# Two late pairs that multiply out four memory heads and fetch four

## The chip, the cores and the metric

One core of a Trainium2 chip runs the whole program. The metric is the device time of one execution in microseconds. DVE is VectorE, ACT is ScalarE, POOL is GpSimd, PE is TensorE and SP is SyncE.

## What is computed

Five residual blocks on 16 images give an output of 16 x 64 x 64 numbers. The change touches the third, a product-key memory with 8 heads, each with its own table of 4096 rows of keys and values:

```python
scores, idx = jax.lax.top_k(sim, PK_TOPK)            # 16 best of 64 keys, for each of two halves
index = (idx0[..., :, None] + idx1[..., None, :])    # 16 x 16 candidate rows
final_scores, pk_idx = jax.lax.top_k(score, FINAL_TOPK)
kv_scores = jax.nn.softmax(final_scores, axis=-1)
k = jnp.einsum('bnhk,bnhkd->bnhd', kv_scores, keys_table[ind])
v = jnp.einsum('bnhk,bnhkd->bnhd', kv_scores, values_table[ind])
```

A causal attention over the tokens of each image, with these k and v per token and head, follows. Since the weight of a row is known from the two key scores, a head's sum over 16 picked rows can also be had as a product of a token-by-4096 weight matrix, zero but for the picks, with the whole table.

## The kernel before

The work runs in pairs of images: 16 images, 8 pairs (p = 0 to 7), each pair 128 tokens, one per partition. A pair passes five parts, each written as a generator on every engine that has a share in it, and each `yield` ends a step. *f*, front: pool attention over the image windows (from `xw` and `xT`, the two layouts of the pair's image), the layer norms, the first attention and the scores of the 8 memory heads against their product keys. *s*, search: on DVE, the 16 best picks of each head (`best`, lookups at L1321 to L1324, `last_pick`), which end in `idx_stage` (row numbers) and `w_of` (softmax weights). *r*, rows: for heads 0 to 5 POOL fetches the 16 picked rows of each token from the table in device memory by indirect DMAs, 128 rows of 512 bytes at a time (L528), and PE sums them by weight (`take`, L699). *d*, dense: for heads 6 and 7 nothing is fetched. The weight of every one of the 4096 rows is made on the fly and the head's whole table, resident in `table_live`, is multiplied. *b*, back: the memory attention, the second attention, the routed feed-forward and the store.

**Fetching.** A pair has 96 indirect DMAs in 6 chunks of 16, each of two half chunks of 8. The buffer `gath` holds 3 chunks; POOL waits (`s_gu`) until PE has taken the half chunk three chunks back, and at a pair's start for the indices (`s_idx`), which it copies to `idx_live` (L512). DVE writes the indices of pair p (L1345) only after POOL has copied those of p - 1. DVE spreads the weights into `w_live` (L1403) in two instructions a pair, each for 3 chunks and each after PE has taken the 3 before. PE turns the sums in two halves (`turn_sums`), and ACT copies them to `kv` (`copy_turned`, `s_kvc`).

**Dense.** A head has 8 pieces of 512 table rows. For each, DVE makes the scores (L1425, `dense_s`, three buffers), ACT takes the exponential (L1130, `dense_e`, one buffer), DVE masks and weights (L1416), PE turns the piece (L885, into one bank), ACT copies it (`dense_t`, one buffer, L916) and PE multiplies four 128-row blocks of the table (L873) into a bank that sums over the head. After the last piece ACT copies the heads to `kv` (L1144, `s_kvd`). The second scores-and-values step of back waits for `s_kvc` and `s_kvd` of its pair.

**Loads.** SP loads the next pair's `xw` and `xT` when the pool sums of the pair before are done (`s_ya`, PE L594). It loads the table of head 6 after pair 0's image; ACT loads that of head 7 later, since the first search uses that buffer as room. The function `load_table` does both.

**Order.** PE, ACT and DVE work in order, and the interleaving of the five parts is written out: `PE_ORDER`, `ACT_ORDER` and `DVE_ORDER` are strings of letters, and each letter runs the next step of that part, for pair after pair (`in_order`). An engine that waits in one step holds up all that stands behind it in its string. POOL has gathers only.

## Time and profile before

| what | value |
|---|---|
| time, median of 3 runs | 1184.84 us (1184.54 to 1185.67) |
| profiled execution: time, span | 1186.64 us, 1184.8 us |
| mean granted TensorE clock | 0.739 of full speed |
| gathers issued on POOL | 768 |
| first wait of POOL, for the first indices | 98.4 us |

A span runs from the first instruction to the last; the execution's time has a little more around it. Busy time of an engine leaves out semaphore, register and DMA-issuing instructions. L numbers are lines of the kernel; a helper's line (L916, a copy) stands for many places, and then the tile tells which. Buffers' names are the program's.

### The profile page before, as it was taken

Reading aid. Unit: us, or ns where it says so; the run is one execution under the profiler, and the core shown is the slowest. Engines: PE = TensorE matmul, PEld = TensorE weight load, DVE = VectorE, ACT = ScalarE, POOL = GpSimd, SP = SyncE. Lnnn points to the kernel's source line nnn. Section 1 sums busy time; section 2 is a strip of 40 time slices with the busy share of each in tenths; the row PEclk is TensorE's granted clock in tenths of the full one; section 3 lists DMA queues with packets and bytes.
Section 4 is the critical chain, followed back from the end, with each engine's and each line's share of the span. In section 5 each row is a group of like instructions: output and inputs, shape, how many; then the busy total and the mean of one; then the engine's idle time right before and its main releaser. Section 6 shows DMA issues by size and latency. Waiting matters only on the chain.

```text
span 1184.8 us, 18565 instructions
## 1 busy us (share of the span) xinstructions
PE 800.3 (68%) x6088; PEld 594.6 (50%) x6088; DVE 828.0 (70%) x3169; ACT 444.1 (37%) x1316; POOL 782.7 (66%) x781
## 2 busy tenths in 40 slices
PE   3463775776777768676778768767786577885163
PEld 2342454555566555564556555545465456653142
DVE  3389699699738995599648994699758976543024
ACT  0311322333533335433353335423543364562042
POOL 0004777777777777777777777777777777777600
PEclk9656567776757867876687867967788688895555
DMA  9303512411511511124212421121111111112100
GB/s 337 142 1 122 171 52 69 167 51 49 194 51 49 192 52 51 50 53 149 92 49 53 178 66 50 49 53 46 52 50 51 50 50 51 51 51 55 45 0 2
DMA packets 31792, 93.26 MB, mean 79 GB/s; under 512 B 13904, under 2 KB 13904, under 8 KB 28368
## 3 DMA queue, kind: packets, MB, share of 16 engines
q0 software_dynamic: 24576, 50.38, 15.6%
q1 hardware_dynamic: 4496, 35.65, 7.8%
q10 hardware_dynamic: 2624, 6.04, 1.5%
q8 instruction: 49, 0.80, 0.3%
q14 instruction: 47, 0.39, 0.1%
HBM read 91.76 MB, written 0.26 MB: 78 GB/s over the span
## 4 chain that ended last, share of the span: by engine, by line
POOL 37%; DVE 26%; PE 15%; issue 14%; ACT 5%; DMA 2%; DVEq 0%; POOLq 0%; SPq 0%; ACTq 0%
POOL gath L528 37%; DVE dense_s L1425 2%; DVE dense_s L1416 2%; DVE fidx L1324 1%; PE front L661 1%; DMA gath<-in_table,idx_live 1%; PE front L556 1%; ACT sp L1079 1%; PE back L807 1%; DVE sims L1323 1%; PE front L873 1%; DVE sims L1321 1%; PE sums L699 1%; DMA xw<-in_xw 1%; PE front L561 1%
## 5 line engine op out<-in xcount | busy, mean ns | idle before, releaser
L528 POOL DMA_INDIRECT gath<-in_table,idx_live x768 | 780.0, 1016 | 238.6 <-issue 228.5
L873 PE MATMUL front<-dense_t,table_live 128*128 128x128 f32 x1024 | 172.8, 321 | 54.3 <-ACT dense_t L916 54.0
L873 PEld LDWEIGHTS front<-dense_t,table_live 128*128 128x128 f32 x1024 | 149.4, 224 | 80.1 <-ACT dense_t L916 53.0
L1130 ACT ACTIVATE dense_e<-dense_s,bias 128x512 f32<-128x512 f32 x128 | 92.6, 723 | 147.1 <-DVE dense_s L1425 144.9
L1416 DVE SCALAR_TENSOR_TENSOR dense_s<-dense_s,dense_e 128x512 f32<-128x512 f32 x128 | 88.6, 692 | 54.3 <-ACT dense_e L1130 52.5
L916 ACT ACTIVATE dense_t<-front 128x512 f32<-128x512 f32 x128 | 76.1, 595 | 95.2 <-PE front L885 94.9
L699 PE MATMUL sums<-gath,w_live 128*32 128x128 f32 x1536 | 80.6, 343 | 40.6 <-DMA gath<-in_table,idx_live 36.0
L1425 DVE SCALAR_TENSOR_TENSOR dense_s<-dist 128x512 f32<-128x512 f32 x128 | 88.0, 687 | 22.6 <-PE front L885 20.4
L885 PE MATMUL front<-packed,dense_s 128*128 128x128 f32 x512 | 93.1, 312 | 9.9 <-DVE dense_s L1416 9.9
L699 PEld LDWEIGHTS sums<-gath,w_live 128*32 128x32 f32 x1536 | 46.9, 133 | 68.8 <-DMA gath<-in_table,idx_live 35.7
L885 PEld LDWEIGHTS front<-packed,dense_s 128*128 128x128 f32 x512 | 71.1, 164 | 16.5 <-issue 16.0
L520 POOL COPY idx_live<-idx_stage 128x64 uint32<-128x64 uint32 (+1 forms) x2 | 0.5, 229 | 98.4 <-DVE idx_stage L1345 98.4
L1079 ACT ACTIVATE sp<-back,max 128x128 f32<-128x128 f32 x128 | 45.0, 380 | 13.2 <-DVE max L1470 13.0
L807 PE MATMUL back<-k_exp,q3T 128*128 128x512 f32 x64 | 41.9, 744 | 0.0
L1444 DVE TENSOR_REDUCE max<-back 128x4 f32<-128x512 f32 x16 | 10.5, 685 | 42.4 <-PE back L739 42.2
L1470 DVE TENSOR_REDUCE max<-back 128x4 f32<-128x512 f32 x32 | 21.9, 690 | 23.4 <-PE back L807 23.3
L556 PE MATMUL front<-q_exp,packed 128*128 128x512 f32 x32 | 27.9, 1021 | 15.2 <-DVE q_exp L1202 15.2
L1190 DVE TENSOR_REDUCE qsum<-xw 128x32 f32<-128x2048 f32 x16 | 35.9, 2277 | 3.1 <-DMA xw<-in_xw 3.1
L739 PE MATMUL back<-kv,k_exp 64*128 64x128 f32 x128 | 34.3, 422 | 0.0
L614 PE MATMUL front<-prob_a,packed 128*128 128x512 f32 x32 | 23.7, 864 | 13.2 <-ACT prob_a L916 13.2
L916 ACT ACTIVATE qk<-front 128x512 f32<-128x512 f32 x32 | 18.8, 596 | 33.8 <-PE front L556 19.1
L1324 DVE TENSOR_REDUCE fidx<-sims 128x16 f32<-128x800 f32 (+2 forms) x35 | 29.8, 853 | 1.2
(301 smaller groups left out, 1704.4 us busy)
## 6 DMA issues: line engine op xcount, KB each, us to landing
xw<-in_xw SPq DMA_DIRECT2D x16, 1024.0 KB
xT<-in_xT SPq DMA_DIRECT2D x8, 2048.0 KB
gath<-in_table,idx_live POOLq DMA_INDIRECT x768, 2.6
packed<-in_packed ACTq DMA_DIRECT2D x1, 1665.5 KB, 20.6
packed<-in_packed ACTq DMA_DIRECT2D x1, 1434.5 KB, 12.1
packed<-in_packed ACTq DMA_DIRECT2D x1, 490.0 KB, 6.6
out_h<-out_sb ACTq DMA_DIRECT2D x8, 32.0 KB
table_live<-in_table SPq DMA_DIRECT2D x1, 0.5 KB, 26.8
```

Source lines behind the costliest of these rows:

```text
L528: eng.indirect_dma_start(gath[:, slot(c, k), :], None, a["table"], bass.IndirectOffsetOnAxis(idx_live[:, side, t:t + 1], axis=0))\
L556: eng.matmul(FB[n][:, :], wk_bd[:, :], q_exp[:, n * 512:(n + 1) * 512], start=True, stop=True)\
L699: ins = eng.matmul(sums[g:g + 32, c % 4 * P:(c % 4 + 1) * P], w_live[:, lo:lo + 32], gath[:, slot(c, k), :], start=(t % 4 == 0), stop=(t % ...
L807: eng.matmul(BB[n % 3][:, :], q3T[:, m * P:(m + 1) * P], k_exp[:, m, half * 4:half * 4 + 4, :], start=False, stop=True).then_inc(s_s3, 1)
L873: ins = eng.matmul(FB[3][:, h * P:(h + 1) * P], table_live[:, h, j + m, :], dense_t[:, m * P:(m + 1) * P], start=(j + m == 0), stop=(j + m ...
L885: ins = eng.transpose(FB[2][:, m * P:(m + 1) * P], dense_s[:, (k - 2) % 3, m * P:(m + 1) * P], ident[:, :])
L916: eng.activation(o, i, ACT.Copy, scale=scale).then_inc(s, 1)
L1079: ins = eng.activation(s3[:, h, :], BB[h // 4 % 3][:, h % 4 * P:(h % 4 + 1) * P], ACT.Exp, bias=max3[:, h:h + 1], accum_out=sum3[:, h:h + 1])
L1130: eng.activation(dense_e[:, :], dense_s[:, k % 3, :], ACT.Exp, bias=bias_of[p % 2][:, k // 8:k // 8 + 1])\
L1324: step(eng.tensor_reduce(fidx[:, :].rearrange("p (h j) -> p h j", h=NH)[:, h:h + n, j:j + 8], o, AX.X, ALU.add))
L1416: eng.scalar_tensor_tensor(sk, sk, 0.0, dense_e[:, :], ALU.is_ge, ALU.mult).then_inc(s_dw, 1)
L1425: eng.scalar_tensor_tensor(dense_s[:, k % 3, :].rearrange("p (b a) -> p b a", b=EIGHT), bc(dist[:, 0, h, :], [EIGHT], [1]), SECOND_MORE, b ...
```

## The change

Pairs 6 and 7 (`late`) multiply out heads 6, 7, 4 and 5, in this order, and fetch heads 0 to 3, so they have 4 chunks of gathers and 32 pieces in place of 6 and 16. The tables of heads 4 and 5 are loaded by SP once the last pair's pool sums are done, over `xw` and `xT`, which nobody reads by then. Small tensors of the dense part grow from two heads to four; `v2` and `o2T` move into the second half of `k_exp` and `sq3` over two masks. The weights are spread chunk by chunk in all pairs. Counts that were p times a constant become sums over pairs. In the late pairs the search leaves out two of its five lookups, the sums are turned in one go, and four heads are copied from dense. The three order strings are replaced; DVE's is shown.

```diff
 DVE_ORDER = (
-    "fffxfxffffxfffffffffffffsssfssssfsssffssfsrssfssssssssssssdffddfddfdddfddfffffddfffddssfdsddrfsdssff"
-    "sdssddsffddssdsssdssdffddffddfddfffffrfffssfsdbbfsddbsbsffddssbsddsfbfddssddssbdsdssdrffbbbfbfbbdfdf"
-    "ffffddbbfdbdbbddddbbdbbddbffddrfdddsfsffsffsdssddsbbssddbsbfddfsddsfssbsddssfrbddfdfffbddbbbbbbfddfd"
-    "dbbfdbdddbbddbbdbbddbffddrfdssfsffssfsdfbbsddssddsbbddssdffssdsfssdfrfbbfffddffbddbbbbfbbbbdbdddddbb"
-    "ddddbbdbbddbffddrfdddsfsffsffsdssddsbbssddbsbfddfsddsfsssddssfrbddfbdddfffbddbbbbbbfddfddbbfdbdddbbd"
-    "dddbbdbbdssrbffdsddbbfsddbbssddfssffdssffsdbssssddssbdffrffbfddbbbbbbdfdffffbbfdbdddbbddddbbdbbddbdd"
-    "dddssrsdsbbddssbddbsddssdsdsbsddsssddssbdddddbddbbbrbbbddddddbbdbdddddbbbbbbdbdddddddddddddddddddddr"
-    "ddbbbbddddbbddbddbbbbbbbbbbbbbbbbrbbbbbbbbbbbbbbbbbbbbbbb"
+    "ffxfxxffffffffffffffffffssfssssfssffsffsssssssffsssfsssfsssfssdrrrddfddfddrfdddddfddfdrddfffdddssdfs"
+    "ddfsdffsdsfddfsddssddsdfsfssfssfssdrrrfddddfddfdfddddfrddfdddbbffdfdbbdddssdfsddfbsdffbdssddffsddbss"
+    "dsbbbssbsssbbfssdfddrrrbfddbrbfddfddddfdfddbfdbrdddfddbbfdbbddfbffddrdssdfbbddsdfbbsffdssdffsssbsbsf"
+    "fbsfssbbfbsrrrssdfddbddfbbddfddrdddbbfdbdddddfddbfdbddrdfddbbbbddssdbffddsdbfbsbbsfssffssffsbsbsffsb"
+    "sfsssdrrfrddbbbfddbddbbddrfddfdfddddbbfdbddrfddfdddbbssdbbddsddbbsddbffdssfsbbsfbsbsffsfsfbsssbssdrr"
+    "rddddffddbdfddrbbbddbfbbdrfdddddbbfdbdfdddfdbdbdrdfdfdbbddfbbdbffssfsfssffsffsbbssbbssfssfssdrrrfddf"
+    "ddfddbdfbdfdfddddfbfdrdddbbbfddbbbddddddddbbdbrsddsddbsddbsddssddbbddsddbbsddbsddsddsbbsdbdbsdsdsrrr"
+    "dddddddbbddrdddbrbbbbbbddddddbbddbrdddddddbdbdddddbbdrbbddbdddddbbbdbdddddddddbbddrddddbddbbbddbbbdd"
+    "ddddbbdbdddddbdbdbbbbbbbbbbbbbbbbbbbbbbbbbbbb"
...
@@ -89,7 +92,40 @@
 CHUNKS_A = 4
 ROWS = CHUNKS * TC
 RING = ROWS // 2
-PIECES = 8 * ND
+LATE = 6
+NL = 4
...
+def late(p):
+
+    return p >= LATE
...
+def multiplied(p):
+    return (6, 7, 4, 5) if late(p) else (6, 7)
...
+def fetched(p):
+    return NH - len(multiplied(p))
...
+def chunks(p):
+    return P * fetched(p) // 8 // TC
...
+def halves(p):
+    return 1 if late(p) else 2
...
+def up_to(count, p):
+
+    return sum(count(q) for q in range(p))
...
+def pieces(p):
+    return 8 * len(multiplied(p))
...
-        dsim = sb("dsim", [P, 2, ND, NKEY])
-        dist_of = [sb(f"dist{n}", [P, 2, ND, NKEY]) for n in range(2)]
+        dsim = sb("dsim", [P, 2, NL, NKEY])
+        dist_of = [sb(f"dist{n}", [P, 2, NL, NKEY]) for n in range(2)]
...
-        v2 = sb("v2", [P, NH, C])
...
+        v2 = k_exp[:, 1, 0:4, :].rearrange("p h (n d) -> p (h n) d", n=2)
+        o2T = k_exp[:, 1, 4:8, :].rearrange("p h x -> p (h x)")
...
+        sq3 = packed[:, at["mask_l"][0]:at["mask_l"][0] + 2 * P].rearrange("p (h d) -> p h d", d=D3)
...
-            return c % (CHUNKS // 2) * TC + in_chunk(k)
+            return c % 3 * TC + in_chunk(k)
...
+        table_of = {4: xw[:, :].rearrange("p (t d) -> p t d", t=TILES),
+                    5: xT[:, :, :].rearrange("p g (n d) -> p (g n) d", n=4),
+                    6: table_live[:, 0, :, :], 7: table_live[:, 1, :, :]}
+
         def load_table(eng, h):
-            eng.dma_start(table_live[:, h, :, :],
-                          a["table"][(NG + h) * NKV:(NG + h + 1) * NKV].rearrange("(j p) d -> p j d", p=P))\
-               .then_inc(s_tab[h], 16)
+            eng.dma_start(table_of[h], a["table"][h * NKV:(h + 1) * NKV].rearrange("(j p) d -> p j d", p=P))\
+               .then_inc(s_tab[h - 4], 16)
 
...
             load_x(0)
-            load_table(eng, 0)
+            load_table(eng, 6)
             for p in range(1, pairs):
 
                 eng.wait_ge(s_ya, 2 * p)
                 load_x(p)
+            eng.wait_ge(s_ya, 2 * pairs)
+            load_table(eng, 4)
+            load_table(eng, 5)
...
-                    eng.tensor_copy(idx_live[:, side, :], idx_stage[:, :]).then_inc(s_idxl, 1)
+                    cols = slice(0, chunks(p) * TC)
+                    eng.tensor_copy(idx_live[:, side, cols], idx_stage[:, cols]).then_inc(s_idxl, 1)
                     eng.wait_ge(s_idxl, p + 2)
-                for c in range(CHUNKS):
+                for c in range(chunks(p)):
+                    g = up_to(chunks, p) + c
...
-                        eng.wait_ge(s_gu, 2 * CHUNKS * p + 2 * c + half + 1)
+                        eng.wait_ge(s_gu, 2 * g + half + 1)
...
-                for c in range(CHUNKS):
+                for c in range(chunks(p)):
...
+            def take(p, c, half):
+                g = up_to(chunks, p) + c
+                if half == 0:
+                    if c in (0, CHUNKS_A):
+                        eng.wait_ge(s_kvc, up_to(halves, p) + c // CHUNKS_A)
+                    eng.wait_ge(s_wl, g + 1)
+                eng.wait_ge(s_g[c][half], (p + 1) * (8 * TC))
+                for k in range(half * TC // 2, (half + 1) * TC // 2):
+                    t = in_chunk(k)
+                    q, lo = t // 4 * 32, TPAD + slot(g, k) * TW - t % 4 * NH
+                    ins = eng.matmul(sums[q:q + 32, c % 4 * P:(c % 4 + 1) * P], w_live[:, lo:lo + 32],
+                                     gath[:, slot(g, k), :], start=(t % 4 == 0), stop=(t % 4 == 3))
+                ins.then_inc(s_gu, 1)
...
-                for n in range(2):
+                for n in range(halves(p)):
...
-                eng.wait_ge(s_kvc, 2 * p + 2)
+                eng.wait_ge(s_kvc, up_to(halves, p + 1))
...
+                        head = multiplied(p)[h]
+                        if j == 0:
+                            eng.wait_ge(s_tab[head - 4], 16)
+                        if k == 3 and p > 0:
                             eng.wait_ge(s_kvd, p)
-                        eng.wait_ge(s_dc, PIECES * p + k - 2)
+                        eng.wait_ge(s_dc, made + k - 2)
                         for m in range(4):
-                            ins = eng.matmul(FB[3][:, h * P:(h + 1) * P], table_live[:, h, j + m, :],
+                            ins = eng.matmul(FB[3][:, h * P:(h + 1) * P], table_of[head][:, j + m, :],
...
+                        i = multiplied(p)[k // 8] - fetched(p)
+                        eng.wait_ge(s_ds, made + k + 1)
...
-                for h in range(ND):
-                    ins = eng.activation(kv[:, :, NG + h], FB[3][:, h * P:(h + 1) * P], ACT.Copy)
+                for h, head in enumerate(multiplied(p)):
+                    ins = eng.activation(kv[:, :, head], FB[3][:, h * P:(h + 1) * P], ACT.Copy)
...
-                    step = Steps(eng, n_search, SEARCH_STEPS, p - 1)
+                    step = Steps(eng, n_search, SEARCH_STEPS - 6 * late(p), 0,
+                                 SEARCH_STEPS * (p - 1) - 6 * max(0, p - LATE))
...
-                gs = slice(heads[0], min(heads[-1] + 1, NG))
-                ds = slice(NG, NH)
+                gs = slice(heads[0], min(heads[-1] + 1, fetched(p)))
+                ds = slice(fetched(p), NH)
...
-                    if h not in heads:
+                    if h not in heads or h >= fetched(p):
                         continue
...
-                    yield from last_pick(step, dist_of[p % 2], ds, hot_)
+                    yield from last_pick(step, dist_of[p % 2][:, :, 0:NH - fetched(p), :], ds, hot_)
...
-                    cols = slice(0, ROWS)
+                    cols = slice(0, chunks(p) * TC)
...
+                nd = ds.stop - ds.start
+                ab, value, index = (t[:, :, 0:nd] for t in (star_ab, star_v, star_i))
+                hot50 = room[:, 0:nd * NC].rearrange("p (h c) -> p h c", h=nd)
+                ranks = room[:, 200:200 + 2 * nd * NC].rearrange("p (n h c) -> p n h c", n=2, h=nd)
+                hot16, val16, key16 = (room[:, lo:lo + 2 * nd * TOPK].rearrange("p (n h j) -> p n h j", n=2, h=nd)
+                                       for lo in (600, 728, 856))
+                before = room[:, 0:2 * nd * NKEY].rearrange("p (n h k) -> p n h k", n=2, h=nd)
...
-                for n in range(2):
-                    eng.wait_ge(s_search, p + 2 if p > 0 else n + 1)
-                    eng.wait_ge(s_gu, CHUNKS + 2 * CHUNKS * p + n * CHUNKS)
-                    eng.tensor_tensor(w_live[:, TPAD:].rearrange("p (t x) -> p t x", x=TW)[:, :, 0:NH],
-                                      bc(w_of[p % 2][:, n * RING:(n + 1) * RING], [NH], [2]), bc(m16[:, :], [RING], [1]),
+                for c in range(chunks(p)):
+                    g = up_to(chunks, p) + c
+                    eng.wait_ge(s_search, p + 2 if p > 0 else c // CHUNKS_A + 1)
+                    eng.wait_ge(s_gu, 2 * (g + 1))
+                    lo = TPAD + g % 3 * TC * TW
+                    eng.tensor_tensor(w_live[:, lo:lo + TC * TW].rearrange("p (t x) -> p t x", x=TW)[:, :, 0:NH],
+                                      bc(w_of[p % 2][:, c * TC:(c + 1) * TC], [NH], [2]), bc(m16[:, :], [TC], [1]),
                                       ALU.mult).then_inc(s_wl, 1)
...
+                made, dist = up_to(pieces, p), dist_of[p % 2]
...
+                        if made + k >= 3:
+                            eng.wait_ge(s_dt, made + k - 2)
+                        h, lo = multiplied(p)[k // 8] - fetched(p), k % 8 * EIGHT
+                        eng.scalar_tensor_tensor(dense_s[:, (made + k) % 3, :].rearrange("p (b a) -> p b a", b=EIGHT),
                                                  bc(dist[:, 0, h, :], [EIGHT], [1]), SECOND_MORE,
                                                  bc(dist[:, 1, h, lo:lo + EIGHT], [NKEY], [2]), ALU.mult, ALU.add)\
                            .then_inc(s_ds, 1)
```

The hunks left out put the counts `up_to(...)`, `fetched(p)` and `pieces(p)` where the constants stood, in the same places on each engine.

## Rows read from the trace of the kernel before

**Rows 1.** The page, part 1: busy us (share of the span), instructions.
```profile
PE 800.3 (68%) x6088; PEld 594.6 (50%) x6088; DVE 828.0 (70%) x3169; ACT 444.1 (37%) x1316; POOL 782.7 (66%) x781
```

**Rows 2.** Waits of POOL: line <- releaser: us in all, times, longest us.
```profile
POOL gath L528 <- issue: 228.5, 750, 0.3
POOL idx_live L520 <- DVE idx_stage L1345: 98.4, 1, 98.4
```

**Rows 3.** Timeline of POOL: start us, us, instruction [idle before]: the last gather.
```profile
1118.97 0.94 POOL L528 DMA_INDIRECT gath<-in_table,idx_live  x1 [0.30 <-issue]
```

**Rows 4.** Busy us by stretch: PE, PEld, DVE, ACT, POOL; clock, DMA share, GB/s.
```profile
98.00:212.00 114.00, 71.76 (x596) 53.26 (x594) 99.58 (x470) 32.06 (x84) 86.30 (x86) 0.62 0.39 125
212.00:955.00 743.00, 539.87 (x4184) 402.72 (x4186) 577.29 (x2267) 300.32 (x889) 570.40 (x563) 0.76 0.25 76
955.00:1050.00 95.00, 75.33 (x605) 60.67 (x598) 57.75 (x116) 55.64 (x149) 72.73 (x72) 0.91 0.19 50
1068.00:1119.00 51.00, 16.14 (x149) 11.47 (x149) 8.76 (x28) 5.25 (x14) 38.51 (x42) 0.53 0.20 54
```

**Rows 5.** Timelines of POOL and PE: pair 4's last gather, and PE taking it.
```profile
735.97 1.01 POOL L528 DMA_INDIRECT gath<-in_table,idx_live  x1 [0.30 <-issue]
...
768.81 0.64 PE L699 MATMUL sums<-gath,w_live 128*32 128x128 f32 x16
```

**Rows 6.** Timelines of POOL and DVE: indices of pairs 6 and 7 written, copied.
```profile
867.00 0.28 POOL L512 COPY idx_live<-idx_stage 128x96 uint32<-128x96 uint32 x1
...
954.65 0.25 DVE L1345 CAST idx_stage<-back 128x96 uint32<-128x96 f32 x1
...
996.29 0.28 POOL L512 COPY idx_live<-idx_stage 128x96 uint32<-128x96 uint32 x1
```

**Rows 7.** Groups of instructions by form: busy us, mean ns, idle before.
```profile
L1416 DVE SCALAR_TENSOR_TENSOR dense_s<-dense_s,dense_e 128x512 f32<-128x512 f32 x128 | 88.6, 692 | 54.3 <-ACT dense_e L1130 52.5
L1425 DVE SCALAR_TENSOR_TENSOR dense_s<-dist 128x512 f32<-128x512 f32 x128 | 88.0, 687 | 22.6 <-PE front L885 20.4 <-DVE sims L1389 0.5 <-DVE candi L1301 0.3
L1323 DVE TENSOR_TENSOR sims<-sims,sims_b 128x800 f32<-128x800 f32 x21 | 20.8, 992 | 0.7
L1403 DVE TENSOR_TENSOR w_live<-w,packed 128x384 f32<-128x384 f32 x16 | 9.0, 563 | 5.3 <-PE sums L699 4.9 <-DVE sims_b L1389 0.3
```

**Rows 8.** Timeline of DVE: two pieces with nothing between them.
```profile
1011.92 0.69 DVE L1425 SCALAR_TENSOR_TENSOR dense_s<-dist 128x512 f32<-128x512 f32 x1
...
1014.20 0.70 DVE L1425 SCALAR_TENSOR_TENSOR dense_s<-dist 128x512 f32<-128x512 f32 x1
```

**Rows 9.** Timeline of DVE: first instructions of pieces among steps of back.
```profile
961.76 0.68 DVE L1425 SCALAR_TENSOR_TENSOR dense_s<-dist 128x512 f32<-128x512 f32 x1
...
973.40 0.69 DVE L1425 SCALAR_TENSOR_TENSOR dense_s<-dist 128x512 f32<-128x512 f32 x1
...
982.47 0.69 DVE L1425 SCALAR_TENSOR_TENSOR dense_s<-dist 128x512 f32<-128x512 f32 x1
...
987.08 0.69 DVE L1425 SCALAR_TENSOR_TENSOR dense_s<-dist 128x512 f32<-128x512 f32 x1
```

**Rows 10.** Timelines of DVE, ACT, chain of waits: pair 7's last piece, kv copies.
```profile
1048.31 0.68 DVE L1425 SCALAR_TENSOR_TENSOR dense_s<-dist 128x512 f32<-128x512 f32 x1
...
1067.97 0.61 ACT L1144 ACTIVATE kv<-front 128x128 f32<-128x128 f32 x2
...
1123.76 0.42 ACT kv L916
```

**Rows 11.** PE's last pool sums, and the load of one table (issue to landing).
```profile
822.61 2.78 PE L594 MATMUL front<-xT,qk 128*32 128x128 f32 x48
...
table_live<-in_table SPq DMA_DIRECT2D x1, 0.5 KB, 26.8
```

**Rows 12.** POOL busy us (gathers) in two stretches, clock, DMA.
```profile
1002.30:1027.20 24.90, 19.18 (x19) 0.93 0.20 52
1070.16:1118.93 48.77, 36.87 (x39) 0.51 0.20 54
```

More of the change, by code:

```diff
@@ L278, in vit_tower_kernel @@
         sum2 = sb("sum2", [P, 8])
-        o2T = sb("o2T", [P, 512])
         stats_b = sb("stats_b", [P, 6])
@@ L371, in vit_tower_kernel @@
         s_simc = sem("key_scores_copied")
-        s_tab = [sem(f"head_table_loaded{h}") for h in range(ND)]
+        s_tab = [sem(f"head_table_loaded{h}") for h in range(NL)]
         s_fz = sem("picks_summed")
@@ L675, in search @@
                 for at, v in ((256, fidx), (384, picks)):
-                    for n, size in ((0, HALF), (1, 32)) if part is None else ((0, HALF),) if part == 0 else ((1, 32),):
+                    for n, size in ((0, HALF),) if part == 0 or late(p) else ((1, 32),) if part == 1 else ((0, HALF), (1, 32)):
                         for lo in range(0, P, size):
@@ L684, in search @@
                 yield
-            def take(p, c, halves=(0, 1)):
-                if 0 in halves and c in (0, CHUNKS_A):
-                    eng.wait_ge(s_kvc, 2 * p + c // CHUNKS_A)
-                if 0 in halves and c % (CHUNKS // 2) == 0:
-                    eng.wait_ge(s_wl, 2 * p + c // (CHUNKS // 2) + 1)
-                for half in halves:
-                    eng.wait_ge(s_g[c][half], (p + 1) * (8 * TC))
-                    for k in range(half * TC // 2, (half + 1) * TC // 2):
-                        t = in_chunk(k)
-                        g, lo = t // 4 * 32, TPAD + slot(c, k) * TW - t % 4 * NH
-                        ins = eng.matmul(sums[g:g + 32, c % 4 * P:(c % 4 + 1) * P], w_live[:, lo:lo + 32],
-                                         gath[:, slot(c, k), :], start=(t % 4 == 0), stop=(t % 4 == 3))
-                    ins.then_inc(s_gu, 1)
+            def take(p, c, half):
[11 more added lines that the diff above has]
+                ins.then_inc(s_gu, 1)
             def turn_sums(p, n):
-                eng.wait_ge(s_sc, 2 * p + n + 1)
+                eng.wait_ge(s_sc, up_to(halves, p) + n + 1)
                 for m in range(4 if n == 0 else CHUNKS - CHUNKS_A):
@@ L1020, in rows @@
             def rows(p):
-                for n in range(2):
+                for n in range(halves(p)):
                     copy_sums(p, n)
```

129 lines of the change are left out of this document (57 added, 72 removed).

## The prediction

> **What bounds the kernel now.** I began with the page's busy shares [rows 1]. No engine is full: DVE 70%, PE 68%, POOL 66%. That says little, since POOL's gathers issue with a gap that the profile does not count as busy. The waits of POOL come second [rows 2]: it waited 98.4 us once, for the first indices, and 750 times 0.3 us, which is the issue of the next gather. The last gather starts at 1118.97 and takes 0.94 [rows 3]. So from about 100 us to 1119.9 POOL gathers without a break, 768 gathers in 1020 us, 1.33 us each, and it sets the end. Behind it stands a tail: 1184.8 - 1119.9 = 64.9 us.
>
> Third, the other engines by stretch [rows 4]. From 212 to 955 us DVE is busy 577.29 of 743 us (78%); from 1068 to 1119 it is busy 8.76 of 51. The room for more multiplying is at the end, not in the middle. In the middle the engines hardly keep up: the last gather of pair 4 starts at 735.97 and PE takes that half chunk at 768.81 [rows 5], 33 us late with the data there. The indices for pair 7 are written at 954.65 and fetched by POOL at 996.29 [rows 6], so the search leads POOL by 42 us. These two leads, not POOL, limit what can be had from the change.
>
> **Part 1, gathers removed.** Pairs 6 and 7 fetch 64 rows per partition and not 96, so 64 gathers go: 64 x 1.33 = 85 us of POOL. Pair 6's indices are fetched at 867.00 as before [rows 6], and its gathers end at 867 + 1 + 85 = 953. If pair 7's indices were there, POOL would end at 953 + 1 + 85 = 1039, and with the tail the span would be 1039 + 65 = 1104. This is the floor.
>
> **Part 2, pieces added.** A head is 8 pieces, so 2 heads in 2 pairs add 32 to the 128. On DVE each is one L1425 and one L1416, 0.687 + 0.692 = 1.38 us [rows 7], 44 us in all; ACT (37% busy [rows 1]) gets an exponential and a copy each. With nothing between them pieces follow each other every 2.28 us (1011.92 to 1014.20), since one buffer each for the turned piece and its copy ties ACT to PE [rows 8]; DVE idles 0.9 of these 2.28 us.
>
> **Part 3, search.** In the two late pairs two of five lookups go, of 128x800 and of 128x320 elements, three instructions each. One of 128x800 is 0.992 us [rows 7], so 2.98 for three. No row has 128x320; it lies between a third of that and the whole, I take 0.45, nearest to its share of 0.40: 1.35 for three. So 4.3 us a pair, 8.6 in all. The last pick over four heads is dearer by a dozen small instructions, 0 to 2 us a pair; I take 1.
>
> **Part 4, weights spread by chunk.** 44 instructions of a third of the width replace 16 of 0.563 us [rows 7]. Each lies between 0.19 us (a third) and 0.563, so 8 to 25 us against 9; I take 0.26, near the third, +3 us over the run. Each also waits until PE has taken the chunk three back, with dense and search instructions queued behind it on DVE and PE's take waiting for it. Before, such waits cost 4.9 us [rows 7]; the finer step needs less of PE, so I book nothing and keep 0 to 5 us.
>
> **Part 5, where the pieces stand.** All three order strings are new, so I counted letters in DVE's. Ahead of pair 7's last search step stood 205 d, 152 f, 146 s, 120 b; now 245 d, 152 f, 142 s, 119 b. A d is one instruction of 0.69 us: 40 x 0.69 = 27.6, less 8.6 and one b of about 1 us, plus 2 for part 3 and 3 for part 4, is 23 us more DVE work before pair 7's indices exist. If idle time takes it all, they come at 955 as before; at the measured 78% they come 23 / 0.78 = 29 us later, at 984. That DVE can be fuller is seen at 98 to 212 us, 99.58 of 114 us (87%) [rows 4]. I take the middle, 969. POOL then waits 16 us for pair 7 and ends at 969 + 1 + 85 = 1055, not 1039; alone this would give 1055 + 65 = 1120.
>
> **Part 6, what is late next: the multiplying of pair 7.** Behind that search step DVE has 75 d where 51 stood, 37.5 pieces for 25.5. Before, from 955 to 1050, the 25.5 pieces and 25 b steps (back of pairs 5 and 6) took 95 us [rows 4]. At 2.28 the pieces alone are 58, so a back step cost (95 - 58) / 25 = 1.5 us. Some block the queue (no new piece from 961.76 to 973.40), some cost almost nothing (pieces start at 982.47 and 987.08 with one between, and three back instructions) [rows 9]. Now 37 back steps stand before the last piece. Lower bound, all hidden: 37.5 x 2.28 = 86 us. Upper: 86 + 37 x 1.5 = 141. The last seven steps of pair 5's back, of which six stood in one block, now stand between pieces, so I take 1.0 each: 86 + 37 = 123 us. The last piece's first instruction on DVE is then at 969 + 123 = 1092. From there to the copy of the products, for which pair 7's back waits, took from 1048.31 to 1067.97, 20 us, because back steps stood in between [rows 10]; two stand there now, so 5 to 20, taken at 8: 1100. Copy to end was 1123.76 to 1184.8 [rows 10], 61 us, a chain that the change leaves as it is but for copies of 0.4 us.
>
> **Sum.** 969 + 123 + 8 + 61 = 1161 us of span. POOL ends 45 us before that copy and is off the path. The profiled execution took 1186.64 us, 1.8 more than its span, and the median is 1184.84, the span itself to 0.1; so I take 1161 for the median, 2% down.
>
> **Parts booked at nothing.** The tables of heads 4 and 5, 2 MB each, go out on SP after pair 7's second pool sums (last matmuls from 822.61, 2.78 us) [rows 11]; nothing is queued behind them on SP. The load of one table at the start landed in 26.8 us, so both are in by 825 + 54 = 879 at the worst. Pair 6's 17th piece needs the first. That pair's search ends before 867, and if it ends 20 us earlier, 16 pieces at 2.28 last to 883, so the load is covered; without that cover it costs some us of the 27 and not more. The shared buffers (v2 and o2T in k_exp, sq3 over a mask) follow program order and add no wait.
>
> A rule that speaks against the change: while pieces run, a gather takes 19.18 / 19 = 1.01 us, and 36.87 / 39 = 0.945 when DVE is nearly idle [rows 12]. 0.064 over the 64 late gathers of one pair is 4 us, and my 1.33 holds it. The Trainium skill, SBUF — State Buffer, section Who interferes with whom, states that a DVE instruction with two SBUF inputs contends with a GpSimd instruction that reads SBUF, and that the loser blocks for the whole instruction; by that the sum would be the third rival's, and the trace has hundredths of a microsecond in its place.
>
> **Rivals.**
> 1. POOL stays the bound: the added work hides in DVE's idle 22% and back steps hide among pieces. Indices at 955: POOL ends at 1041, the span is 1041 + 65 = 1106, and the dense path, 955 + 86 + 5 + 61 = 1107, is level with it. For it: 166 us of DVE idle between 212 and 955. Against it: PE's 33 us of lateness [rows 5].
> 2. Slower: DVE's queue becomes the bound and absorbs nothing. Indices at 984, 1.5 us for each back step (141), the copy 20 late: 984 + 141 + 20 + 61 = 1206. It decides once the last piece starts on DVE after 1184.8 - 61 - 8 = 1116. For it: the middle ran at 78% although POOL gave the engines no cause to wait. Against: the 87% stretch and the pieces at 982 to 987 [rows 9].
> 3. Two-input DVE instructions hold POOL up: two of 0.69 in 2.28 us leave 40% of the time, so a late gather would take 1.25 / 0.4 = 3.1 us, 64 of them 200 us, and the end is 969 + 200 + 65 = 1234. The gathers in [rows 12] speak against it.
> 4. It doesn't do what it says: a table is late, some us, inside the range.
>
> **Chances.** Forecast (1128 to 1182): 0.61. First rival (1104 to 1128): 0.13. Between 1182.5 and 1187.2, which a measurement of this kernel (0.2%) can't tell from no change: 0.06. Second rival: 0.18. Third: 0.02. So faster 0.74, same 0.06, slower 0.20. The range runs from 1112, within the first rival, to 1200, short of the second's 1206; less than 2 in 10 is left out.
>
> **What will show it.** In the trace after: pair 7's indices written at about 969 (955 to 984 by the rivals), POOL waiting some 16 us for them, the last gather near 1055, the last L1425 near 1092, kv from front some 8 us later, and the tail released by that copy and not by a gather; 2.3 us from piece to piece where no back step stands between. If the tail follows the last gather, the first rival holds. The forecast fails most easily at the 1.0 us per back step and at the half that idle time takes.

## The result, and the profile after

The changed kernel takes 1126.89 us (median of 4 runs, 1121.12 to 1130.12) against 1184.69 of the kernel before beside it: ratio 0.9514, 95% interval 0.9485 to 0.9544. Forecast were 1161 us and a gain of 2%; it is 4.9%. The time lies in the range given and in what was written for the first rival, that POOL stays the bound (1104 to 1128), which had a chance of 0.13. The range reached down to 1112, into that rival's time, so a time inside it says nothing for the chain behind the 1161. The profiled execution took 1130.12 us, 1.8 more than its span of 1128.3, as before.

The page's part 1 after, which answers to [rows 1]:

```profile
PE 794.9 (70%) x6308; PEld 614.7 (54%) x6308; DVE 858.7 (76%) x3249; ACT 479.5 (42%) x1380; POOL 733.0 (65%) x717
```

Waits of POOL after (line, releaser, us in all, times, longest), which answer to [rows 2]:

```profile
POOL gath L572 <- issue: 209.8, 688, 0.3
POOL idx_live L564 <- DVE idx_stage L1389: 102.4, 1, 102.4
POOL gath L572 <- POOL idx_live L555: 5.6, 7, 0.8
```

POOL still waits for nothing but its first indices. The forecast's 16 us of waiting for pair 7's indices are not there. The timelines of POOL, DVE, ACT and PE after say why (start us, us, instruction, idle before it); they answer to [rows 3, 6, 10]:

```profile
104.00 1.11 POOL L572 DMA_INDIRECT gath<-in_table,idx_live  x1 [0.94 <-POOL idx_live L564]
...
911.63 0.22 DVE L1389 CAST idx_stage<-back 128x64 uint32<-128x64 f32 x1
...
967.83 0.24 POOL L555 COPY idx_live<-idx_stage 128x64 uint32<-128x64 uint32 x1
...
1051.92 0.66 DVE L1471 SCALAR_TENSOR_TENSOR dense_s<-dist 128x512 f32<-128x512 f32 x1
...
1053.71 1.18 POOL L572 DMA_INDIRECT gath<-in_table,idx_live  x1 [0.30 <-issue]
...
1060.04 1.08 ACT L1187 ACTIVATE kv<-front 128x128 f32<-128x128 f32 x4
...
1063.66 0.60 ACT L958 ACTIVATE kv<-sums 128x512 f32<-128x512 f32 x1 [2.11 <-DVE out_sb L1590]
...
1066.99 0.59 PE L778 MATMUL back<-causal_b,ident_b 128*128 128x512 bf16 x1 [1.52 <-ACT k_exp L958]
```

Pair 7's indices are written at 911.63, 56 us before POOL takes them, where the kernel before had them at 954.65 and 42 us ahead [rows 6], and the forecast at 969. The dense path (1060.04) and the path of the last gather (1063.66) end 3.6 us apart. Which work ended last is told by the profile's chain of waits, followed back from the end (start us, us, what):

```profile
1032.46 2.69 DMA gath<-in_table,idx_live
...
1036.28 3.55 PE back L864 x16
...
1054.11 1.16 PE front L915 x8
...
1060.04 1.08 ACT kv L1187 x4
1061.12 0.43 ACT sums_sb L958
...
1063.29 2.20 PE back L767 x16
```

It leaves POOL with the gather of 1032.46, 21 us ahead of the last one (20 us in a second profile of this kernel), and goes on through pair 6's back stage and the last pieces on PE to the copies on ACT. So POOL sets the time up to there, and the queues of PE and ACT set the 20 us or so between it and the tail. In the kernel before, the last gather itself is on the chain:

```profile
1118.97 2.43 DMA gath<-in_table,idx_live
```

So the span fell by 56.5 us in this way: POOL's last gather ends at 1054.9 for 1119.9, 65.0 us earlier; the rest of the kernel behind it takes 73.4 us for 64.9, 8.5 more. POOL's 65.0 are 64 gathers fewer at the old 1.329 us from start to start (85.0), less a start 4.0 us later (104.00 for 99.99) and a slower gather: 949.7 us over 703 intervals is 1.351, 0.022 more each, 15.8 over the 704. (85.0 - 4.0 - 15.8 = 65.2; the last gather itself is 0.24 longer.)

Busy us by stretch after (PE, PEld, DVE, ACT, POOL; clock, DMA share, GB/s), which answer to [rows 4]:

```profile
102.00:225.00 123.00, 70.53 (x659) 52.54 (x656) 106.14 (x486) 36.65 (x89) 93.30 (x93) 0.76 0.40 134
225.00:912.00 687.00, 517.91 (x4181) 402.60 (x4182) 584.27 (x2293) 312.54 (x909) 528.91 (x515) 0.80 0.26 81
912.00:1055.00 143.00, 115.85 (x926) 95.60 (x924) 85.61 (x181) 83.10 (x221) 110.56 (x106) 0.88 0.18 49
1055.00:1128.30 73.30, 40.63 (x197) 29.51 (x195) 27.24 (x79) 25.26 (x92) 0.00 (x0) 0.61 0.01 2
```

DVE is busy 584.27 of the 687 us in the middle, 85%, where it was 78%. Up to pair 7's indices it has 690.4 us of work (106.14 + 584.27) for 676.9 before (99.58 + 577.29), 13.5 more, and does it in 810 us and not in 857. More work came through in less time, and no case of the forecast had the indices come earlier than before.

### The profile page after: what moved, and what is told of

Its sections match the earlier page's. It is cut to its first block, busy times and chain, and to the rows that moved or that the text cites. A ratio compares the mean times of both kernels' runs of the same rounds, so it can differ in the third digit from the quotient of the medians.

```text
span 1128.3 us, 19230 instructions
## 1 busy us (share of the span) xinstructions
PE 794.9 (70%) x6308; PEld 614.7 (54%) x6308; DVE 858.7 (76%) x3249; ACT 479.5 (42%) x1380; POOL 733.0 (65%) x717
## 4 chain that ended last, share of the span: by engine, by line
POOL 62%; issue 21%; PE 7%; DVE 5%; ACT 2%; DMA 2%; POOLq 0%; DVEq 0%; SPq 0%
POOL gath L572 62%; DMA xw<-in_xw 1%; PE front L915 1%; DMA gath<-in_table,idx_live 1%; PE back L864 1%; PE back L767 1%; ACT sp L1121 0%; PE back L780 0%; PE front L600 0%; PE front L617 0%; PE front L705 0%; PE front L927 0%; PE front L605 0%; POOL idx_live L555 0%; PE back L848 0%
## 5 line engine op out<-in xcount | busy, mean ns | idle before, releaser
L572 POOL DMA_INDIRECT gath<-in_table,idx_live x704 | 729.2, 1036 | 219.3 <-issue 209.8
L1173 ACT ACTIVATE dense_e<-dense_s,bias 128x512 f32<-128x512 f32 x160 | 116.1, 725 | 172.6 <-DVE dense_s L1471 168.8
L1464 DVE SCALAR_TENSOR_TENSOR dense_s<-dense_s,dense_e 128x512 f32<-128x512 f32 x160 | 110.5, 690 | 70.6 <-ACT dense_e L1173 68.0
L958 ACT ACTIVATE dense_t<-front 128x512 f32<-128x512 f32 x160 | 95.4, 596 | 101.7 <-PE front L927 101.1
L1471 DVE SCALAR_TENSOR_TENSOR dense_s<-dist 128x512 f32<-128x512 f32 x160 | 109.7, 686 | 22.2 <-PE front L927 20.8
L927 PE MATMUL front<-packed,dense_s 128*128 128x128 f32 x640 | 114.3, 308 | 0.0
L927 PEld LDWEIGHTS front<-packed,dense_s 128*128 128x128 f32 x640 | 89.7, 162 | 5.1 <-issue 3.6
L958 ACT ACTIVATE k_exp<-back 64x512 f32<-64x512 f32 (+1 forms) x32 | 18.2, 592 | 39.8 <-PE back L784 18.3
L780 PEld LDWEIGHTS back<-kv,k_exp 64*128 64x128 f32 x128 | 26.7, 240 | 6.2 <-issue 4.9
L1121 ACT ACTIVATION_READ_ACCUMULATOR sp<-back,max 128x1 f32 x128 | 29.3, 229 | 0.0
```

Source lines behind the costliest of these rows:

```text
L572: eng.indirect_dma_start(gath[:, slot(g, k), :], None, a["table"], bass.IndirectOffsetOnAxis(idx_live[:, side, t:t + 1], axis=0))\
L780: ins = eng.matmul(BB[1 + n][:, h % 4 * P:(h % 4 + 1) * P], qc[:, h * P:(h + 1) * P], kv[0:C, :, h], start=False, stop=(h % 4 == 3))
L927: ins = eng.transpose(FB[2][:, m * P:(m + 1) * P], dense_s[:, (made + k - 2) % 3, m * P:(m + 1) * P], ident[:, :])
L958: eng.activation(o, i, ACT.Copy, scale=scale).then_inc(s, 1)
L1121: ins = eng.activation(s3[:, h, :], BB[h // 4 % 3][:, h % 4 * P:(h % 4 + 1) * P], ACT.Exp, bias=max3[:, h:h + 1], accum_out=sum3[:, h:h + 1])
L1173: eng.activation(dense_e[:, :], dense_s[:, (made + k) % 3, :], ACT.Exp, bias=bias_of[p % 2][:, i:i + 1])\
```

## The experiments

Three theories are kept apart. **T**: gathers on POOL bound both kernels, and what held the indices back before was the order of the steps, not the capacity of DVE. **P**, the prediction's: the middle runs at the pace that DVE allows, so more work there delays the indices. **R**: the gathers removed do it alone.

**The new order without the change.**

```diff
-LATE = 6
+LATE = 8
```

In the order strings the 32 d of each late pair that are too many are gone, and the takes, lookups and sums that come back are set in. The weights are spread by chunk, as in the changed kernel.

> The order of the changed kernel, but with two heads multiplied out in every pair as before: all 768 gathers, 16 pieces in pairs 6 and 7 too, the two added tables not loaded. Theory T (gathers on POOL bound both kernels; what held the indices back in the kernel before was its order of steps, not the capacity of DVE): the indices of pairs 5, 6 and 7 are written at about 665, 790 and 905 to 925 us, as in the changed kernel and 42 to 30 us ahead of the kernel before, although no gather is gone; POOL waits for nothing after its first indices and goes at 1.35 us a gather, so the last one starts near 104 + 767 x 1.351 = 1140, and with 65 to 74 us behind it the kernel ends 1205 to 1214, 2% slower than before. Theory P (the prediction's: DVE's work sets when indices come, whatever the order): the indices of pair 7 come at about 955 and the time is that of the kernel before, 1185.

Measured: 1193.24 us, ratio 1.0095 (1.0065 to 1.0125). Timelines of DVE, POOL and PE of this run:

```profile
903.10 0.26 DVE L1387 CAST idx_stage<-back 128x96 uint32<-128x96 f32 x1
...
998.35 0.27 POOL L553 COPY idx_live<-idx_stage 128x96 uint32<-128x96 uint32 x1
...
1118.42 0.94 POOL L570 DMA_INDIRECT gath<-in_table,idx_live  x1 [0.30 <-issue]
...
1123.15 3.67 PE L765 MATMUL back<-xcT,packed 64*64 64x128 f32 x16
```

Not one gather is gone, yet pair 7's indices come at 903.10, 51 us earlier than before and 95 us ahead of POOL. Theory P falls: the order moved them. It is not the spread by chunk, which the run with the old order to 870 us (below) has too: up to pair 5 that run and the changed kernel have the same steps and differ in their order alone, and pair 5's indices come at 714.03 and 665.14 us. Nor is it TensorE's clock: from pair 3's indices to pair 7's the granted clock, a mean between its two levels, was 0.75 of full speed in this run, not higher than the 0.77 of the kernel before. And since POOL is the bound, the order brings nothing: the last gather starts at 1118.42 as before (1118.97). The kernel is even slower, as pair 7's memory queries stand behind the last sums here (1123.15, 3.67 us), as in the changed kernel. The 1.35 us a gather that was expected is wrong, and with it theory T's time of 1205 to 1214: it is (1118.42 - 101.7) / 767 = 1.326. PE's lateness is gone too: it takes pair 4's last half chunk 11 us behind POOL's last gather for it, in this run and in the changed kernel, where it was 33 [rows 5].

What the order does to DVE is seen between the indices of pair 3 and those of pair 7. Busy us by stretch, kernel before:

```profile
441.00:955.00 514.00, 368.24 (x2860) 275.37 (x2864) 396.48 (x1543) 213.32 (x633) 394.64 (x390) 0.77 0.23 67
```

The changed kernel, between the same two writes:

```profile
443.00:912.00 469.00, 349.47 (x2795) 276.12 (x2792) 395.02 (x1546) 210.11 (x602) 360.68 (x353) 0.80 0.25 77
```

That is 396.48 and 395.02 us of DVE work, in 514 and in 469 us. DVE's longest waits between the indices of pairs 3 and 5, before:

```profile
DVE dense_s L1416 <- ACT dense_e L1130: 10.3, 12, 1.6
DVE o L1489 <- PE back L823: 8.8, 1, 8.8
DVE dense_s L1425 <- PE front L885: 8.6, 3, 7.2
DVE max L1470 <- PE back L807: 5.2, 6, 1.4
DVE g L1461 <- PE back L790: 3.4, 2, 3.0
```

and after:

```profile
DVE dense_s L1464 <- ACT dense_e L1173: 10.7, 17, 1.1
DVE idx_stage L1389 <- PE back L722: 2.0, 1, 2.0
DVE max L1490 <- PE back L780: 1.4, 1, 1.4
```

The wait inside a piece stays; those for PE's steps of the back stage and for its turned pieces are nearly gone. All waits of DVE for PE in these stretches sum to 33.5 us before and 6.3 after, those for ACT to 19.6 and 14.4. So about half of DVE's idle time here, 62.6 of 266 us, was the old queue standing behind PE.

**More DVE work in either order.** In pairs 3 to 6 the first operation of each piece is done once more, into a spare buffer, in the changed kernel and (with its own indices) in the kernel before:

```diff
+                        if 3 <= p <= 6:
+                            eng.scalar_tensor_tensor(spare[:, :].rearrange("p (b a) -> p b a", b=EIGHT),
+                                                     bc(dist[:, 0, h, :], [EIGHT], [1]), SECOND_MORE,
+                                                     bc(dist[:, 1, h, lo:lo + EIGHT], [NKEY], [2]), ALU.mult, ALU.add)
```

> The changed kernel; in pairs 3 to 6 DVE does the first of a piece's two operations (0.69 us, two SBUF inputs) once more into a spare buffer, 80 operations, 75 of them ahead of pair 7's indices: 52 us of DVE work. Theory P (DVE's work sets when indices come, one for one): indices of pair 7 at 911.6 + 52 = 964. Theory T: much of it lies in time that DVE had free, indices of pair 7 at 920 to 945. In both POOL needs them only at about 968 to 976, so it doesn't wait. Of the gathers: over the trace of the changed kernel, a gather is longer by 0.15 to 0.2 us for each us of it beside a two-input operation of DVE; so 55 us more of these, three quarters of them beside a gather, make the gathers 6 to 9 us longer and the time 1133 to 1136. If gathers are not held up by DVE, 1127.

> The kernel before, its order and its two heads, with the first operation of each piece done twice in pairs 3 to 6: 64 operations of 0.69 us, some 56 of them, 39 us, ahead of pair 7's indices. In the new order 52 us of the same work moved these indices by 26 to 37 us, from 901 to 912 to 938. Theory P (DVE's work sets when indices come, one for one, as the prediction had it): 954.6 + 39 = 994, just ahead of POOL's need at 996, and 1185 to 1195. Theory T (the order's waits set it, work in free time of DVE costs less than its length): 960 to 980, POOL doesn't wait, and the time is 1185 to 1192, the rise being gathers beside two-input operations. If indices come later than 996, POOL waits for them and the time goes up by as much.

Measured: 1149.76 us in the new order, ratio 0.9709 (0.967 to 0.9748); 1209.35 in the old, 1.0207 (1.0187 to 1.0227). Timelines of DVE and ACT, new order:

```profile
937.68 0.22 DVE L1390 CAST idx_stage<-back 128x64 uint32<-128x64 f32 x1
...
1072.23 0.66 DVE L1476 SCALAR_TENSOR_TENSOR dense_s<-dist 128x512 f32<-128x512 f32 x1
...
1080.11 1.08 ACT L1188 ACTIVATE kv<-front 128x128 f32<-128x128 f32 x4
```

Timeline of DVE, old order:

```profile
991.25 0.25 DVE L1346 CAST idx_stage<-back 128x96 uint32<-128x96 f32 x1
```

and the waits of POOL there:

```profile
POOL gath L529 <- issue: 222.8, 730, 0.4
POOL idx_live L521 <- DVE idx_stage L1346: 94.9, 1, 94.9
POOL gath L529 <- PE sums L700: 33.1, 24, 5.9
```

In the old order 55 of these operations, 37.8 us, stood ahead of pair 7's indices and moved them from 954.65 to 991.25, 36.6 us: one for one, as theory P had it, and theory T's 960 to 980 is wrong. The time of both theories was too low here: the engines fell so far behind that POOL waited 33.1 us for room in `gath`, PE not having taken the rows. In the new order 74 operations, 50.6 us, moved the indices to 937.68, by 26 to 37 us (two profiles of the changed kernel have 911.63 and 901.04): half to three quarters. POOL waited for nothing, but the time rose by 23 to 24 us all the same, which neither theory had: the last piece came 134.6 us behind the indices, at 1072.23, and the dense path took over the end. So the changed kernel has this path close behind POOL.

**Which path sets the end.** The changed kernel with 32 gathers less, with 8 pieces less, and with both:

```diff
+def left_out(p, c, half):
+    return 2 <= p <= 5 and (c, half) == (5, 1)
...
-    return 8 * len(multiplied(p))
+    return 24 if p == 7 else 8 * len(multiplied(p))
```

> The changed kernel once more, beside the three that leave work out of it. Two paths end within 3 us of each other in its trace: the last gather (ends 1054.7; the copy of the sums to kv 1063.7) and the last piece (about 1052; the copies of the dense heads to kv 1060). 1121 to 1130, as measured.

> The changed kernel without the last 8 of the 96 gathers in each of pairs 2 to 5, 32 in all (the sums then take what the buffer held). Theory T (POOL alone sets the end): 32 x 1.351 = 43 us off, 1084. Theory D (the chain pair 7's indices, the pieces behind them, the copies to kv sets the end as well): the pieces behind the indices took 132 to 140 us in the changed kernel and in the three runs that moved the indices, so indices at 905 to 912, last piece at 1037 to 1052, copies 8 us later, and the time 1112 to 1125, only 2 to 15 us off.

> The changed kernel with only 24 of the 32 pieces in pair 7 (the fourth head keeps what pair 6 left in its bank). Theory D alone (the pieces set the end, POOL doesn't): 8 pieces at 3.6 us are 29 us off, 1098. Theory T, or both paths together: the last gather stays at 1050 to 1055 and the time at 1120 to 1127, 0 to 7 us off.

> The changed kernel without the 32 gathers and without the 8 pieces of pair 7. If two paths end together (last gather 1011, last piece 1010 to 1025), the two edits together give what neither gives alone: 1085 to 1100. If one path alone sets the end, no more than the better of the two single edits.

Measured (us; the ratio to the kernel before with its interval, and from the timelines the end of the last gather and the start of the two last copies to kv):

| run | time | ratio | last gather | kv from front | kv from sums |
|---|---|---|---|---|---|
| changed again | 1125.41 | 0.9508 (0.9485 to 0.9531) | 1048.6 | 1053.8 | 1057.4 |
| 32 gathers less | 1105.89 | 0.933 (0.930 to 0.9361) | 1021.3 | 1036.0 | 1039.6 |
| 8 pieces less | 1120.68 | 0.946 (0.9422 to 0.9498) | 1050.9 | 1027.9 | 1055.5 |
| both | 1104.43 | 0.9325 (0.9265 to 0.9385) | 1019.1 | 1013.0 | 1035.2 |

32 gathers are 43 us of POOL, and 19.5 came out of the time: more than theory D, by which the pieces set the end as well, had (2 to 15), and less than half of what T had. The last gather itself ends only 27 us earlier, since POOL waited 6.7 us for PE and the mean gather took 1.041 us for 1.028. The chain of waits of this run leaves POOL for good in the middle:

```profile
472.86 2.50 DMA gath<-in_table,idx_live
```

From there to the end it runs over DVE, PE and ACT. So POOL sets the time of the changed kernel but for its last steps, and some 20 us behind it stand the queues of the other engines. It is not the pieces alone: without 8 of them the kernel gains 4.7 us, within the intervals, and with both edits no more than with the gathers alone. There the sums reach kv 16 us after the last gather has ended, for 9 in the changed kernel; in PE's order the last steps of pair 6's back stage stand ahead of the last take. The chain of that run goes through these steps, from 1014.0 to 1034.3 us; no run took them away.

**The forecast with the order it was made from.** Two kernels have four heads in the last two pairs and the old order. The first keeps it to pair 7's indices:

> Four heads multiplied out in the last two pairs, but the steps in the order of the kernel before up to the write of pair 7's indices, with 13 of pair 6's 32 pieces set among them; behind that write the order of the changed kernel. Theories T and P: the indices of pair 7 come late, at 955 to 984 (the prediction took 969), POOL waits for them up to 16 us or for its ring, the pieces behind them end near 1092, and the time is 1150 to 1175. Theory R (the gathers removed do it alone, the order is of no account): indices near 912, no wait on POOL, 1127.

Measured: 1205.72 us, ratio 1.0172 (1.0119 to 1.0226), outside what was expected. Waits of POOL:

```profile
POOL gath L572 <- PE sums L740: 55.6, 11, 39.7
POOL idx_live L555 <- DVE idx_stage L1389: 14.3, 1, 14.3
```

POOL stood 39.7 us because PE's order has a row of pieces ahead of a take, so this run tells nothing of the size. The second keeps the old order to 870 us only and has no such row:

```diff
 PE_ORDER = (
-    "xffxffffffffffffffffffbfffffffsffffffsfrfdfrrddfdfdfddddrdddfdfdfdfrddrfdfdrddddfrfddfdfffffdrddrddf"
...
+    "xffxffffffffffffffffffffbffsffffffrsffrfdddfrffdfffdrddfffdfrdddrfdfrdddrdddrffffrdsfffrfddfddddfrff"
...
```

> Four heads in the last two pairs; the first 512 steps of PE, 501 of ACT and 568 of DVE (to about 870 us) in the order of the kernel before, the spread of the weights cut into chunks where it stood, and everything behind them in an order made anew, takes first, then pieces, so that PE doesn't stand in a row of pieces as in the other run with the old order. Theory T: up to there the indices come as before (pair 6's at about 835, 44 us behind the changed kernel), pair 7's at 925 to 955, POOL waits little or nothing and its last gather starts near 1050, and the pieces of pairs 6 and 7 that the old order has not made by then end last: the last one at 1075 to 1095, the time 1145 to 1170, around the 1161 that was forecast. Theory R (the gathers removed do it alone): 1121 to 1130, as the changed kernel.

Measured: 1179.55 us, ratio 0.9954 (0.9933 to 0.9975). Waits of POOL:

```profile
POOL idx_live L555 <- DVE idx_stage L1389: 6.8, 1, 6.8
```

Timelines of DVE, POOL and ACT:

```profile
962.79 0.22 DVE L1389 CAST idx_stage<-back 128x64 uint32<-128x64 f32 x1
...
1051.08 0.95 POOL L572 DMA_INDIRECT gath<-in_table,idx_live  x1 [0.31 <-issue]
...
1111.61 0.69 DVE L1471 SCALAR_TENSOR_TENSOR dense_s<-dist 128x512 f32<-128x512 f32 x1
...
1120.31 1.08 ACT L1187 ACTIVATE kv<-front 128x128 f32<-128x128 f32 x4 [1.25 <-PE front L915]
```

This is the chain of the forecast: indices at 962.79 (forecast 969), a short wait of POOL, its end at 1052 (1055), the last piece late at 1111.61 (1092), the copy 8.7 us behind (8), and 61.6 us to the end at 1181.9 (61). With the old order to 870 us the two added heads are worth 0.5%; the new order makes it 4.9%, though by itself, with two heads, it cost 0.9%. Behind 870 us this run has an order of its own, so a part of the difference may lie there. Theory R falls. The numbers expected for T were too early as well: indices by 8 us at the least, the last piece by 17, the time by 10.

**One input or two.** The added operation is a reduction over 600 columns instead:

```diff
+                            eng.tensor_reduce(spare[:, k % 8:k % 8 + 1],
+                                              table_live[:, 0, :, :].rearrange("p t d -> p (t d)")[:, 0:600], AX.X, ALU.max)
```

> As the run with the scores twice, but the added operation is a reduction over 600 columns of one SBUF input, of about the same length, 80 times in pairs 3 to 6. The indices of pair 7 as in that run (964 by P, 920 to 945 by T). If it is the second input that holds gathers up, they are longer by 0.04 to 0.07 us for each us beside a reduction, 2 to 3 us in all, and the time is 1127 to 1130; if any DVE work does it, 1133 to 1136 as with the scores twice.

Measured: 1152.4 us, ratio 0.973 (0.9703 to 0.9757), indices at 942.96, and POOL waited 18.3 us for room in `gath`. That is far above both times expected (1127 to 1136), as with the scores twice: 74 x 0.769 = 56.9 us of work stand ahead of the indices, and the last piece came at 1075.3. Of the gathers: with the reductions POOL is busy 726.2 us, with the two-input operations 739.3, and the mean gather is 1.027 and 1.044 us. The changed kernel's two profiles have 1.028 and 1.036, and the three below with its work in other orders 1.032 to 1.039, so the reductions cost the gathers nothing that can be seen, and the 1.044 lies only just outside.

**A better order.** The changed kernel with its first 30 to 45 steps on each engine in the old order, with its end (from 920 us) ordered anew, and with both. The end, on PE:

```diff
-    "bddbddrrddbrddbddrbddbdrbbdbddrddddbddrbddddbddbddrddbddrbddbddrddbddbddbddbddrrddbddbddrbddbddrddbb"
-    "ddrbddddbddbddrddbddbddrdbrbbbbbbbbbbbbbbbbbb"
+    "bddbddrrddbdrdbddbrddbdbrbdbdddddrdbddbddddbdrdbddddbddrbrddbddrbddbddbddbddrddbddbrddbddrbddddbddbd"
+    "rdbdddddrbdbddddbddbrdddbbrrbbbbbbbbbbbbbbbbb"
```

> The changed kernel; from about 920 us on the order of the steps is made anew, so that the back stage of pair 6 and the last pieces end ahead of the last gather. In the two profiles of the changed kernel the copy of the last sums to kv starts 8.8 to 9.0 us after the last gather has ended (before: 3.8), since ACT stands in pair 6's output store and PE makes pair 7's memory queries only after it. With that out of the way 4 to 6 us less: 1119 to 1122, ratio to the kernel before 0.946 to 0.949 against 0.951. If what counts is only the last gather and the 61 us behind the memory scores, and other work slips in between again, no change: 0.951.

> The changed kernel with the first 30 to 45 steps of each engine in the order of the kernel before, and nothing else moved. The first gather started at 101.7 to 104.5 us in six profiles of the new order and at 100.0 before, and POOL goes without a break from there: 2 to 4 us less, 1122 to 1124, ratio 0.948 to 0.950. If the engines' chain behind POOL (20 us later than POOL, by the run with fewer gathers) is what sets the end, no change.

> Both edits, the start of the kernel before and the end made anew. If they add up 6 to 10 us less than the changed kernel: 1115 to 1119, ratio 0.943 to 0.946, and faster than both kernels.

Measured: 1120.63 us for the end, ratio 0.9462 (0.9446 to 0.9477); 1121.26 for the start, 0.9458 (0.9438 to 0.9477); 1115.01 for both, 0.9403 (0.9383 to 0.9423). Timelines of POOL, ACT and PE with both:

```profile
99.98 1.10 POOL L572 DMA_INDIRECT gath<-in_table,idx_live  x1 [0.94 <-POOL idx_live L564]
...
1046.39 0.95 POOL L572 DMA_INDIRECT gath<-in_table,idx_live  x1 [0.30 <-issue]
...
1051.82 0.60 ACT L958 ACTIVATE kv<-sums 128x512 f32<-128x512 f32 x1 [1.21 <-PE sums L748]
...
1052.47 0.61 PE L778 MATMUL back<-causal_b,ident_b 128*128 128x512 bf16 x1 [0.69 <-ACT kv L958]
```

Both edits pay, and they add up; the start and both together gained a little more than expected (0.948 to 0.950 and 0.943 to 0.946). POOL starts 4 us earlier, the last sums reach kv 4.5 us after the last gather has ended (1047.3) and not 9, and PE goes on at once, since pair 7's memory queries are already made. With both, the last gather (1046.39) is on the chain of waits, as in the kernel before. Both shorten the path through POOL and leave the pieces' number as it is; that the time follows is what a kernel bound by POOL does. The end made anew also brings the dense heads to kv earlier (1043.2 for 1060.0), so its gain was not tried on POOL's path alone. This version beats both kernels.

## Why the prediction was wrong, by its steps

The sum was a chain of four terms. Set against the changed kernel and against the run with the old order to 870 us:

| term | forecast | changed kernel | old order to 870 us |
|---|---|---|---|
| pair 7's indices | 969 | 911.6 | 962.8 |
| to the last piece | 123 | 140.3 | 148.8 |
| to the copy to kv | 8 | 8.1 | 8.7 |
| to the end | 61 | 68.3 | 61.6 |
| sum | 1161 | 1128.3 | 1181.9 |

- **What bounds the kernel now**: right for POOL, wrong in its last sentence. The two leads, 33 us of PE's lateness [rows 5] and 42 us of the search [rows 6], were read as what the engines can do. They were what the old order let them do: with the new order and all 768 gathers the search led by 95 us and PE was 11 us late.
- **Part 1** (64 gathers, 85 us): right in the count; the gathers that are left are 0.022 us dearer, and the first starts 4 us later. The forecast had booked neither, and with its own gathers POOL ends at 1054.9 where the floor had 1039.
- **Parts 2 to 4**: the count of pieces is right, and no wait for the spread weights bears on POOL. From the first indices to pair 7's, DVE's work grew by 13.5 us where 23 were counted.
- **Part 5 is the step that failed.** It had more work delay the indices, from 955 to 969. They came 43 us earlier than before, at 911.6, with more work ahead of them. The bounds, 955 and 984, held the old indices plus nothing or plus the work at 78% full, and both ends took the old interleaving for granted, though the part itself begins with all three order strings being new. It read DVE's idle time as a limit of the engine, where about half of it (33.5 of 62.6 us between the indices of pairs 3 and 5) was DVE waiting for PE. For the old order the part holds in kind: 37.8 us of added work moved the indices by 36.6 us, where it took 14 for 23 between 0 and 29, and its 969 is near the 962.8 there.
- **Part 6** (123 us, 86 to 141): 140.3 in the profile shown and 144.6 in the second, at its upper end and above, and 134.6 with the scores twice and 148.8 with the old order to 870 us, where POOL did not set the end. A back step costs about its full 1.5 us, not the 1.0 taken: this term was sized too small. The copy 8 us later is right (8.1). The 61 us to the end are 68.3, as the path of the last gather ends 3.6 us later and pair 7's memory queries stand behind pair 6's output; with these out of the way it is 61.3 from the sums' copy (1051.82 to 1113.1).
- **Parts booked at nothing**: right. The tables go out at 778.5 and 779.6 and are in by 798.7; the first matmul with one starts at 871.8, and none waited.
- **Rivals.** The first came true in kind: POOL waits for nothing but its first indices and bounds the kernel but for its end. Its mark, that the tail follows the last gather, came only in part, as the chain leaves POOL 21 us ahead of it. That the time fits its 1104 to 1128 is partly luck: POOL ends 14 us behind its 1041, the rest takes 8.5 us longer, its indices at 955 were too late, and it had 0.13. The second, 1206, did not come. Its reading, that DVE's queue absorbs nothing, holds for the old order, but with four heads and that order to 870 us the span was 1181.9, and the 1205.72 of the other run came with PE's row of pieces. The third did not come, see below. "Against it: PE's 33 us of lateness" was the argument that took the chance from the first rival, and it was a reading of the old order.

## What to carry to other kernels

Where a hand-made order decides who waits, the busy share of an engine in the middle of a run is a fact about that order and not a capacity: ask what its waits are before the idle time is divided through. When a change rewrites the order, give the case in which the old waits vanish a price and a chance of their own. And two edits that are each worth little can be worth much together: here fewer gathers in the old order gave 0.5%, the new order without them cost 0.9%, both together gave 4.9%.

## What the runs showed of the hardware

A gather on POOL takes longer in the mean when DVE works on two inputs beside it. Over the changed kernel's trace, 209 gathers that have a two-input operation of DVE (TENSOR_TENSOR or SCALAR_TENSOR_TENSOR) beside them for less than a tenth of their time take 0.947 us in the mean, and 241 that have one for over 70% take 1.075; in the kernel before, 303 take 0.944 and 222 take 1.062. That is 0.12 to 0.13 us in the mean, and it falls on few: half of the 241 take 0.961 us or less, and the longest, 2.41 us at 567.26, has six of DVE's two-input operations beside it. So the hundredths of a microsecond of the prediction are a mean. The changed kernel has more of such gathers (34% for 29%), which is where part of the slower pace comes from. The Trainium skill, SBUF — State Buffer, section Who interferes with whom, says that a DVE operation with two inputs in SBUF contends with a GpSimd instruction that reads SBUF, and that tensor_reduce never contends on trn2. The means agree with the first. The run with the reductions (1.027 us a gather) does not speak against the second, but with 1.028 to 1.039 in five profiles without added work, one profile does not show it. The block for a whole instruction, which the third rival priced for every late gather, is not what most gathers show; why they escape it was not tried.

The same steps in the same order do not run at the same pace each time: the changed kernel, its second profile and the run with two heads have equal order up to pair 6, but for two neighbouring steps of ACT, and POOL took that pair's indices at 878.5, 875.5 and 871.4 us, of which 2 us are an earlier start in the last. Differences of POOL's pace below 1% between two profiles were given no cause here.
